# Closing an image earlier in its step, and splitting the blended block in one piece

**Profile.** The page is one execution under the profiler, slowest core; times in us unless marked ns, Lnnn a source line. Parts: engine busy times, 40 slices in busy tenths (PEclk is TensorE's granted clock), DMA queues, the critical chain, the costliest instruction groups (busy, mean ns, idle before and its releaser), DMA issues. The chain is left out here.

```text
span 3977.5 us, 94584 instructions
## 1 busy us (share of the span) xinstructions
PE 3816.2 (96%) x26630; PEld 3462.0 (87%) x26630; DVE 3620.8 (91%) x9274; ACT 3126.2 (79%) x8201; POOL 2329.1 (59%) x2602
## 2 busy tenths in 40 slices
PE   8899999999999999999999999999999999999977
PEld 8898898989989899898998989899898998989955
DVE  6899998989989899898998989999898998989976
ACT  4587887878878788787887878788787887878877
POOL 0465665656656565665656656566565665656576
PEclk9999999999999999999999999999999999999999
DMA  4566666766666666666666666666666666666655
GB/s 136 153 215 204 205 217 192 220 198 215 218 194 216 196 215 210 201 216 193 218 206 205 215 198 218 200 211 216 200 214 197 214 216 193 219 191 218 204 177 178
DMA packets 378263, 807.43 MB, mean 203 GB/s; under 512 B 49712, under 2 KB 50304, under 8 KB 378240
## 3 DMA queue, kind: packets, MB, share of 16 engines
q1 hardware_dynamic: 279168, 537.28, 43.9%
q0 software_dynamic: 99072, 269.88, 20.6%
HBM read 537.22 MB, written 269.75 MB: 203 GB/s over the span
## 5 line engine op out<-in xcount | busy, mean ns | idle before, releaser
L292 POOL DMA_INDIRECT blend<-centre_table,rows x2048 | 1977.3, 965 | 578.5 <-issue 562.4
L503 PE MATMUL sim_ps<-class_t,stage 128*128 128x80 f32 x7936 | 973.5, 277 | 4.4 <-DVE found L418 2.0
L503 PEld LDWEIGHTS sim_ps<-class_t,stage 128*128 128x128 f32 x7936 | 950.0, 196 | 9.4 <-DVE found L418 5.1
L333 ACT ACTIVATE square<-blend 128x256 bf16<-128x256 f32 x2048 | 830.2, 421 | 125.4 <-DVE blend L403 124.9
L430 DVE SCALAR_TENSOR_TENSOR blend<-blend,alpha,image 128x256 f32<-128x256 f32 x2048 | 851.1, 474 | 28.8 <-ACT alpha L338 28.8
L529 PE MATMUL conv_ps<-y_hi,w_hi 128*128 128x512 f32 x2048 | 859.9, 420 | 9.0 <-ACT y_hi L328 9.0
L320 ACT ACTIVATE result<-conv_ps,bias 128x512 f32<-128x512 f32 x1024 | 648.7, 684 | 233.9 <-PE conv_ps L534 233.8
L343 ACT ACTIVATE image<-xt_ps 128x1024 f32 (+1 forms) x495 | 509.0, 1028 | 397.5 <-PE xt_ps L515 396.3
L529 PE MATMUL conv_ps<-y_hi,w_lo 128*128 128x512 f32 x2048 | 810.9, 396 | 0.0
L403 DVE TENSOR_TENSOR blend<-blend,image 128x1024 f32<-128x1024 f32 x512 | 622.4, 1216 | 126.5 <-DMA blend<-centre_table,rows 126.5
L288 POOL COPY rows<-index 128x4 uint32 (+1 forms) x496 | 333.8, 673 | 620.4 <-PE yt_ps L494 619.8
(11 more groups left out here) (60 smaller groups left out, 3819.5 us busy)
## 6 DMA issues: line engine op xcount, KB each, us to landing
out_dram<-result SPq DMA_DIRECT2D x512, 512.0 KB
stage<-in_x_dram SPq DMA_DIRECT2D x496, 512.0 KB, 4.7
blend<-centre_table,rows POOLq DMA_INDIRECT x2048
blend<-in_x_dram SPq DMA_DIRECT2D x16, 512.0 KB, 3.7
centre_table<-centre POOLq DMA_DIRECT2D x16, 80.0 KB, 3.7
blend<-in_L_conv_fc_w_dram SPq DMA_DIRECT2D x1, 256.0 KB, 2.8
blend<-in_L_conv_centroids_dram SPq DMA_DIRECT2D x1, 80.0 KB, 1.9
bias<-in_L_conv_fc_b_dram SPq DMA_DIRECT2D x1, 1.0 KB, 2.7
```

Of the source, the lines that this page charges most:

```text
L292: pool.indirect_dma_start(blend[:, u, t, :], None, table, bass.IndirectOffsetOnAxis(rows[:, u, t:t + 1], 0)).then_inc(s_gather[u], 16)
L333: nc.scalar.activation(square[:, t], blend[:, (u + 2) % U, t], ACT.Square, accum_out=distance[:, u % 2, t:t + 1]).then_inc(s_dist, 1)
L503: last = nc.tensor.matmul(sim_ps[:, t, :], stage_of(b, u)[:, k, t * P:(t + 1) * P], class_t[:, k, :], start=(k == 0), stop=(k == KC - 1))
```

**Starting point.**

| what | before |
| --- | --- |
| median of 3 runs | 3976.71 us (3976.09 to 3976.93) |
| profiled execution: time, span | 3979.35 us, 3977.5 us |
| mean granted TensorE clock | 0.979 |
| TensorE (PE), VectorE (DVE), ScalarE (ACT), GpSimd (POOL) busy | 96%, 91%, 79%, 59% |
| steady stretch 1900 to 2040 us: PE, DVE, ACT, POOL busy of 140 us | 140.00, 135.92, 117.04, 87.22 us |
| DVE blend L403 waiting for the gather, all | 126.5 us, 47 times |
| PE yt_ps L494 waiting for DVE blend L430, all | 79.7 us, 49 times |
| PE conv_ps L534 waiting for DVE y_lo L410, all | 52.5 us, 15 times |
| first and last centre (DVE L443), 16 of them | 143.8 and 3780.7 us: 242.5 us an image |
| half of a head (L328) and of a rest (L410), mean | 602 and 681 ns |
| head and rest of a whole block in one instruction (L347, L396), mean | 1022 and 1223 ns |
| two steps after it: blend (L430) starts, transposes (L494) after it start | 2101.77, 2103.49 us |
| steady block: index (L351) starts and lasts, then x_lo (L396), then blend L403 start | 2037.65 and 0.20, 2037.94, 2039.08 us |
| start of count (L436) to start of centre (L443) in the closing step | 2081.39 to 2081.87 us |

**Reference program.**

```python
sim = einsum('bchw,nc->bnhw', l2_normalize(features, axis=1), l2_normalize(centroids, axis=1))
idx = argmax(sim, axis=1)
mask = one_hot(idx, N, axis=1)
sum_x = einsum('bnhw,bchw->bnc', mask, features)
count = sum(mask, axis=(2, 3))[:, :, None]
cent = sum_x / maximum(count, 1.0)
delta = einsum('bnhw,bnc->bchw', mask, cent) - features
alpha = exp(-mean(square(delta), axis=1, keepdims=True))
x = features + alpha * delta
out = relu(einsum('bchw,oc->bohw', x, fc_w[:, :, 0, 0]) + fc_b[None, :, None, None])
```

**Modification.** Head and rest of a blended block are each made by one instruction, and the convolution waits for the whole of each. The transposes report once a block and not once a half. In the step that closes an image TensorE adds the last block to the sums ahead of the similarities and not behind them; VectorE makes count and reciprocal right after the rest and ahead of the maximum, and the multiplication that gives the centres goes from VectorE to ScalarE, between the head and the squares. The new helper closes(b, j, u) names this step.

```diff
--- before.py
+++ after.py
@@ -174,6 +174,10 @@
 
             return live(b, j, u, 0) and not live(b, j, u, CONV)
 
+        def closes(b, j, u):
+
+            return isinstance(j, int) and j == 0 and u == 0 and live(b, j, u, 1)
+
         def first_image(b):
             return isinstance(b, int) and b == 0
 
@@ -259,7 +263,7 @@
                         pool.wait_ge(s_rows, done(n, 2))
 
                     if behind(b, j, u, GATHER + U):
-                        pool.wait_ge(s_yt, done(n - U, KC))
+                        pool.wait_ge(s_yt, done(n - U))
                     elif u >= 2:
                         pool.wait_ge(s_xt, done(BLOCKS - U + u))
                     if fresh:
@@ -323,9 +327,14 @@
                     n = i - CONV
                     if behind(b, j, u, CONV + 1):
                         act.wait_ge(s_conv, done(n - 1, OC))
-                    for k in range(KC):
-                        act.wait_ge(s_yt, done(n, KC) - KC + k + 1)
-                        nc.scalar.activation(y_hi[:, k], yt_ps[:, k], ACT.Copy).then_inc(s_y_hi, 1)
+                    act.wait_ge(s_yt, done(n))
+                    nc.scalar.activation(y_hi[:, :, :], yt_ps[:, :, :], ACT.Copy).then_inc(s_y_hi, 1)
+                if closes(b, j, u):
+                    act.wait_ge(s_cchain, b * 2)
+
+                    if behind(b, j, u, BLOCKS + 1):
+                        act.wait_ge(s_table, landed(b - 2))
+                    nc.scalar.activation(centre[:, :], sum_ps[:, 0:C], ACT.Copy, scale=count[:, 1:2]).then_inc(s_centre, 1)
                 if live(b, j, u, BLEND):
                     n = i - BLEND
                     act.wait_ge(s_delta, done(n))
@@ -405,10 +414,15 @@
                     n = i - CONV
                     if behind(b, j, u, CONV + 1):
                         dve.wait_ge(s_conv, done(n - 1, OC))
-                    for k in range(KC):
-                        dve.wait_ge(s_y_hi, done(n, KC) - KC + k + 1)
-                        nc.vector.tensor_tensor(y_lo[:, k], yt_ps[:, k], y_hi[:, k].bitcast(FP32),
-                                                ALU.subtract).then_inc(s_y_lo, 1)
+                    dve.wait_ge(s_y_hi, done(n))
+                    nc.vector.tensor_tensor(y_lo[:, :, :], yt_ps[:, :, :], y_hi[:, :, :].bitcast(FP32),
+                                            ALU.subtract).then_inc(s_y_lo, 1)
+                if closes(b, j, u):
+
+                    dve.wait_ge(s_sum, done(i - 1))
+                    nc.vector.tensor_scalar(count[:, 0:1], sum_ps[:, C:C + 1], 1.0, None, ALU.max).then_inc(s_cchain, 1)
+                    dve.wait_ge(s_cchain, b * 2 - 1)
+                    nc.vector.reciprocal(count[:, 1:2], count[:, 0:1]).then_inc(s_cchain, 1)
                 if live(b, j, u, 0):
                     dve.wait_ge(s_sim, done(i))
                     nc.vector.reduce_max(top[:, :], sim_ps[:, :, :], AX_X).then_inc(s_top, 1)
@@ -430,17 +444,6 @@
                         last = nc.vector.scalar_tensor_tensor(blend[:, slot, t], blend[:, slot, t], alpha[:, u % 2, t:t + 1],
                                                               place[:, t], ALU.mult, ALU.add)
                     last.then_inc(s_y, 1)
-                if isinstance(j, int) and j == 0 and u == 0 and live(b, j, u, 1):
-
-                    dve.wait_ge(s_sum, done(i - 1))
-                    nc.vector.tensor_scalar(count[:, 0:1], sum_ps[:, C:C + 1], 1.0, None, ALU.max).then_inc(s_cchain, 1)
-                    dve.wait_ge(s_cchain, b * 2 - 1)
-                    nc.vector.reciprocal(count[:, 1:2], count[:, 0:1]).then_inc(s_cchain, 1)
-                    dve.wait_ge(s_cchain, b * 2)
-
-                    if behind(b, j, u, BLOCKS + 1):
-                        dve.wait_ge(s_table, landed(b - 2))
-                    nc.vector.tensor_scalar(centre[:, :], sum_ps[:, 0:C], count[:, 1:2], None, ALU.mult).then_inc(s_centre, 1)
 
             schedule(dve, step)
 
@@ -485,7 +488,7 @@
                     pe.wait_ge(s_y, done(n))
 
                     if behind(b, j, u, CONV + 1):
-                        pe.wait_ge(s_y_lo, done(n - 1, KC))
+                        pe.wait_ge(s_y_lo, done(n - 1))
                     else:
 
                         pe.wait_ge(s_lo, done(i - 2))
@@ -493,7 +496,9 @@
                         for t in range(T):
                             last = nc.tensor.transpose(yt_ps[:, k, t * P:(t + 1) * P], blend[:, (u + 1) % U, t, k * P:(k + 1) * P],
                                                        ident[:, :])
-                        last.then_inc(s_yt, 1)
+                    last.then_inc(s_yt, 1)
+                if closes(b, j, u) and not alone(b, j, u):
+                    sums(b, j, u)
                 if live(b, j, u, 0):
                     pe.wait_ge(s_load[u], landed(b * GROUPS + j))
                     if behind(b, j, u, 1):
@@ -503,7 +508,7 @@
                             last = nc.tensor.matmul(sim_ps[:, t, :], stage_of(b, u)[:, k, t * P:(t + 1) * P], class_t[:, k, :],
                                                     start=(k == 0), stop=(k == KC - 1))
                     last.then_inc(s_sim, 1)
-                if not alone(b, j, u):
+                if not alone(b, j, u) and not closes(b, j, u):
                     sums(b, j, u)
                 if live(b, j, u, 0):
 
@@ -522,14 +527,14 @@
 
                     if behind(b, j, u, CONV + 1):
                         pe.wait_ge(s_result, done(n - 1, OC))
+                    pe.wait_ge(s_y_hi, done(n))
                     for k in range(KC):
-                        pe.wait_ge(s_y_hi, done(n, KC) - KC + k + 1)
                         for o in range(OC):
                             for w in (w_hi, w_lo):
                                 nc.tensor.matmul(conv_ps[:, o], w[:, k, o * P:(o + 1) * P], y_hi[:, k],
                                                  start=(k == 0 and w is w_hi), stop=False)
+                    pe.wait_ge(s_y_lo, done(n))
                     for k in range(KC):
-                        pe.wait_ge(s_y_lo, done(n, KC) - KC + k + 1)
                         for o in range(OC):
                             last = nc.tensor.matmul(conv_ps[:, o], w_hi[:, k, o * P:(o + 1) * P], y_lo[:, k],
                                                     start=False, stop=(k == KC - 1))
```

**Effect.** Change in run time: -3.1%.

| what | before | after |
| --- | --- | --- |
| median, 4 runs of each | 3976.4 us | 3854.36 us (3853.63 to 3855.01) |
| ratio to before, 95% interval | | 0.9694 (0.9678 to 0.9711) |
| profiled execution: time, span | 3979.35 us, 3977.5 us | 3853.63 us, 3851.8 us |
| mean granted TensorE clock | 0.979 | 0.996 |
| start of the first and of the last centre, and so us an image | 143.8, 3780.7: 242.5 | 145.6, 3639.7: 232.9 |

The kernel is 122 us faster. The two spans differ by 125.7 us, and the starts of the centres divide that: the 15 intervals between centres give 142.8 us (3636.9 less 3494.1), the stretch behind the last centre takes 15.3 us back, and the stretch ahead of the first one 1.8 us.

A forecast was written before the change was run, and what follows sets the result against it. TensorE was taken to set the pace away from the closing steps, at 7.26 us a steady block. From 3976.4 us, 56 us of stall and 30 us of clock came off and 15 us were added: 3906 us, range 3858 to 3962.

The forecast's parts named there:

- Where the stall was, and that the earlier centres would shorten it: Closing step, once an image: the blend's subtraction starts after 6.84 us without work; bringing the centres forward cuts this.
- How much earlier the centres would be: Closing step: the centre would end near 2078.9 us instead of 2082.35, about 3.5 us earlier.
- about 3.5 us of the stall go: Wait at each image's closing step: about 3.5 us shorter, a gain of 56 us over 16 closings.
- 2 us for the clock: TensorE behind the closing stall: sparing its clock's fall gains up to 4 us a closing; half counted, 30 us.
- The charge of 15 us for whole blocks: Steady blocks: lost overlap of heads and rests costs 0.03 us a block, 15 us in all.
- the other way feared: Steady blocks: loop's last part 0.2 us longer, VectorE sets the pace, 480 blocks lose some 95 us; slower given 0.09.

**Why the prediction was right in its direction and too small.**

The kernel became 3.1% faster, 3976.4 to 3854.36 us; 3906 us with a range of 3858 to 3962 had been forecast. The main cause of the gain is that the centres' table is now written early enough, and ahead of the step's output store and input load, so that the gathered rows arrive in time: the wait of some 7 us that VectorE had once an image (97.7 us over 14 images before, 1.2 us after) disappears, and with it the fall of TensorE's clock that followed. Between two centres the kernel needs 232.9 us in place of 242.5, 142.8 us over 15 intervals.

- **Where the stall was, and that the earlier centres would shorten it: right.** With the reordered closing alone the kernel took 3843.58 us, with the whole-block instructions alone 3989.44 us, against 3972.21 us of the kernel before measured beside them. With the table write of the changed kernel held back until behind the output store it took 3997.1 us, and the centres were 242.2 us apart again.
- **How much earlier the centres would be: right.** From the start of the heads in the closing step to the end of the centre it was 6.60 us before and 3.13 us after, 3.47 us less; 3.5 had been forecast.
- **The step that failed: that this shift is also what goes of the stall ("about 3.5 us of the stall go").** This term was mis-sized. The sum counted 3.5 us an image of stall and 2 us for the clock, 86 us in all; measured were 5.6 us of TensorE's idle time and about 4 us of slow clock, 142.8 us over the intervals. The sum took the 15 us from the centre to the subtraction as fixed, but most of it is transfers, and these got shorter. Before, the 80 KB table write was issued at 2083.28 us, the 512 KB output store at 2083.35 and the next input load at 2083.99; GpSimd went on after 3.90 us, and after the change, with the store 4.4 us behind the write, after 2.10 us. So GpSimd could start on the rows 5.3 us earlier in the step (6.14 us behind the start of the heads in place of 11.43), and not 3.5.
- **The larger part of the gain between centres came without an earlier write, from a shorter way between write and subtraction.** With the changed kernel's write held until it stood as late in its step as before (7.52 and 7.53 us behind the start of the heads), but 0.89 us ahead of the store, an image took 234.6 us, 7.9 us less than before. The reordered step has its output ready a little later (store 8.41 us behind the start of the heads in place of 7.60), and this alone took the write from 0.07 to 0.89 us ahead of the store. From the start of the write to the subtraction it was 9.72 us there and 14.09 before: 1.8 us of the difference lie in the write, 0.1 in the issue of the four gathers, 2.4 in the time from the end of the fourth to the subtraction (2.11 and 4.55 us). For these 2.4 us the timeline suggests a reason that was not tested: the next step's store and load were issued among the four gathers before (2090.60 and 2091.24 us, the fourth ending at 2092.82), and behind them with the held write (store at 2034.80, the fourth ending at 2034.51). The 3.5 us by which the write may start earlier without the hold bring 1.6 us more. With the write 2.0 us later again, behind store and load, it landed in 4.1 us, and an image took 242.2 us, though the order of the work on TensorE, VectorE and ScalarE was that of the change. Whether the store or the load slows the transfers was not separated. A store just ahead does not always slow the write this much: at the sixteenth closing, where no input is loaded any more, the write came 1.66 us behind a store in both kernels with a held write and landed in 1.9 us (1.57 us behind one in the kernel before, where it landed in 3.1). The DMA page of the Trainium skill (DMA: Bandwidth & Descriptors), in "Queues, rings and completion order", says that each DMA engine serves its queues in turn, a packet at a time; a small write beside large ones would then be served more slowly, and the 2.0 and 4.1 us agree with that.
- **The clock: half of its cost had been counted, all of it went.** Before, the granted clock was 0.50 (1.2 GHz) behind the closing stall, in which TensorE had stood 3.26 and 2.91 us with little work between; TensorE was busy 3394.1 us over 14.3 images, after the change 3334.3 us for the same matmuls. In the kernel whose write was held to 0.89 us ahead of the store the wait for the rows was still 1.8 us at each of 14 closings (25.7 us in all), and the clock stayed at 1.00 from 300 to 3660 us. The page "TensorE: Matmul & The Clock Gate" of the Trainium skill, in its Part 1, says that the clock depends on how busy the engine has been of late; the falls behind the stall agree.
- **The charge of 15 us for whole blocks: right in size by luck, and in the wrong place.** It was laid on 480 steady blocks, with 0.03 us each, for the lost overlap of heads and rests. There the loss is hidden, and the other way feared, that VectorE would set the pace in these blocks and cost 95 us, did not come either: VectorE waits for heads in most blocks, but TensorE is busy for 3334.3 of 3340 us, and with whole blocks alone the centres came no further apart (241.8 us, 242.5 before). It falls in the last image, where nothing is left to classify and each block's chain of engines sets the pace: there the stretch behind the last centre went from 196.8 to 212.1 us, and it was 196.1 us with halves and the new closing, 211.7 us with whole blocks and the old one.

The last image shows where the price comes from. First the waits of the kernel before in the middle of it, then those after the change (us in total, times, longest):

```profile
PE yt_ps L494 <- DVE blend L430: 30.2, 29, 1.5
...
PE conv_ps L529 <- ACT y_hi L328: 7.4, 29, 0.4
```

```profile
DVE y_lo L418 <- ACT y_hi L331: 34.2, 25, 2.2
PE conv_ps L534 <- ACT y_hi L331: 31.2, 25, 1.3
...
PE yt_ps L497 <- DVE blend L444: 9.0, 21, 0.5
```

TensorE waits 1.2 us a block for whole heads where it had waited 0.3 us for half of them, and a block there takes 5.8 us (blend at 3751.32, 3757.11 and 3762.94) in place of 5.4 (3884.44 and 3889.80). Some of the 15 us is slow clock: four times in this stretch the granted clock fell to 0.50 (3719.2 to 3722.4 us is the first), and the block with the fall took 6.7 us in place of 5.8, which makes about 4 us.

What stays open: the three parts of the reordered closing (the sums ahead of the similarities, count and reciprocal ahead of the maximum, the multiplication on ScalarE) were not tried one by one, so what each gives to the 3.5 us of the earlier centre is not known. The 1.8 us by which the first centre comes later are not explained; they appear in all five kernels measured after the kernel before.

**What to carry to other kernels.**

Where a short transfer stands on the path, look in the timeline for the large transfers that are issued beside it: in this kernel, moving the short one just ahead of them saved more than the time by which it was moved, and the durations read beside them are not fixed terms of a sum. When a stall of TensorE is shortened, price also the slow clock behind it, from the rows. Before halves are made into one instruction, look for the stretch in which the engine that hides the lost overlap has nothing else to do; here it was the last image, which got 15 us longer, though the whole kernel without whole blocks (ratio 0.9677) was not clearly faster than with them (0.9694; the intervals overlap).

**What had not been expected of the hardware.**

- The same 80 KB write to HBM landed in 2.0 us (median of 16) when it was issued 4.4 or 0.9 us ahead of a 512 KB store, in 3.7 us when it was issued together with one, and in 4.1 us when it was issued 1.1 us behind a 512 KB store and 0.5 us behind a 512 KB load.
- The stall did not have to go entirely for the clock to stay up: with 1.86 us of wait of VectorE for the rows at a closing step TensorE's clock stayed at 1.00, with 6.84 and 7.05 us it fell to 0.50.
- In the last image the granted clock was 0.95 on average after the change (3700 to 3836 us) and 1.00 before (3826 to 3962 us), though no wait of TensorE there was longer than 1.3 us after the change and the longest before was 1.5 us; TensorE was busy for 99.3 of 136 us after and 103.5 before. It went with the whole blocks: with these alone the clock was 0.96 there (3833 to 3969 us), with the reordered closing alone 1.00 (3690 to 3826 us).
